# Second expert layer with high and low weights side by side as one 512-column operand

### What is the reference?

```python
# ffn: 8192 tokens, d = 256, H = 1024, 16 experts, cap = 512
buf = jnp.zeros((n_exp, cap, d), x.dtype).at[idx, safe_pos].add(jnp.where(keep[:, None], xf, 0.0))
h = jax.nn.relu(jnp.einsum('ecd,edh->ech', buf, W1) + b1[:, None, :])
y = jnp.einsum('ech,ehd->ecd', h, W2) + b2[:, None, :]
out = y[idx, safe_pos] * gate[:, None]
...
x = x + attn(xn, ...) + ffn(xn, ...)      # x on the right: the layer norm of the input
```

### What was edited?

The high and low parts of the second layer's weights lie next to each other in one tensor, `w2_parts`, chunk by chunk. For each chunk one matmul of 512 columns multiplies the high hidden part by both, high into the first half of a bank and low into the second half; the low hidden part by the high weights is a second matmul of 256 columns into the first half. A tile of slots thus fills a bank, and the four tiles use the two banks in turn. VectorE adds both halves to the result one after the other, and each tile is handed over and given back by itself.

```diff
-        def y_tile(s, last_one):
-            return xt_ps[0][:, 0:C] if last_one and s == S - 1 else y_ps[s // 2][:, s % 2 * C:(s % 2 + 1) * C]
-        def y_ends(s, last_one):
-            return s % 2 == 1 or last_one and s == S - 2
+        def y_tile(s):
+            return y_ps[s % 2]
...
-            w2_hi.append(sb(f"w2_hi{q}", [P, HC, C], F32R))
-            w2_lo.append(sb(f"w2_lo{q}", [P, HC, C], F32R))
+            w2_parts.append(sb(f"w2_parts{q}", [P, HC, 2, C], F32R))
...
-            return w2[:, ks, :], w2_hi[q][:, ks, :], w2_lo[q][:, ks, :]
+            return w2[:, ks, :], w2_parts[q][:, ks, 0, :], w2_parts[q][:, ks, 1, :]
...
             scatter(0)
-            banks = 0
             for s in range(S):
-                if s == 0 or y_ends(s - 1, True):
-                    banks += 1
-                    pool.wait_ge(y_free, 2 * (E - 1) + 2 + banks)
+                pool.wait_ge(y_free, S * (E - 1) + 2 + s + 1)
                 scatter_tile(1, s)
...
                 for s in range(S):
-                    if s % 2 == 0:
-                        pe.wait_ge(y_free, 2 * e + s // 2 + 1)
+                    pe.wait_ge(y_free, S * e + s + 1)
                     rows = slice(s * P, (s + 1) * P)
-                    y = y_tile(s, last_one)
+                    y = y_tile(s)
                     for n in range(HC):
                         if s == 0:
                             pe.wait_ge(h_lo_ready, HC * e + n + 3)
-                        mm(y, hT_hi[:, n, rows], w2_hi[q][:, n, :], start=(n == 0), stop=False)
-                        mm(y, hT_hi[:, n, rows], w2_lo[q][:, n, :], start=False, stop=False)
-                        last = mm(y, hT_lo[:, n, rows], w2_hi[q][:, n, :], start=False, stop=(n == HC - 1))
-                    if y_ends(s, last_one):
-                        last.then_inc(y_done, 1)
+                        mm(y[:], hT_hi[:, n, rows], w2_parts[q][:, n, :, :].rearrange("p a c -> p (a c)"),
+                           start=(n == 0), stop=False)
+                        last = mm(y[:, 0:C], hT_lo[:, n, rows], w2_parts[q][:, n, 0, :], start=False, stop=(n == HC - 1))
+                    last.then_inc(y_done, 1)
...
-                banks = 0
                 for s in range(S):
-                    if s == 0 or y_ends(s - 1, last_one):
-                        banks += 1
-                        dve.wait_ge(y_done, 2 * e + banks)
-                    last = v.scalar_tensor_tensor(res[q][:, s, :], y_tile(s, last_one), record(e, s, 3), res[q][:, s, :],
-                                                  ALU.mult, ALU.add)
-                    if y_ends(s, last_one):
-                        last.then_inc(y_free, 1)
+                    dve.wait_ge(y_done, S * e + s + 1)
+                    for part in range(2):
+                        last = v.scalar_tensor_tensor(res[q][:, s, :], y_tile(s)[:, part * C:(part + 1) * C], record(e, s, 3),
+                                                      res[q][:, s, :], ALU.mult, ALU.add)
+                        if part == 0:
+                            link(last)
+                    last.then_inc(y_free, 1)
                 if not last_one:
-                    dve.wait_ge(y_free, 2 * e + 4)
+                    dve.wait_ge(y_free, S * e + S + 2)
                     v.memset(s1[:, 6, :], 0.0).then_inc(res_ready, 1)
```

More of the change, by code:

```diff
@@ L187, in program @@
         early.close()
-        w1_hi, w1_lo, w2_hi, w2_lo = [], [], [], []
+        w1_hi, w1_lo, w2_parts = [], [], []
         def split_weights(q):
@@ L1177, in _ @@
             with dve.Fori(0, E // 2 - 1) as i:
-                start[0] = base + 2 * i
+                start[0] = base + 2 * (S + 1) * i
                 expert(i, 0)
                 expert(i, 1)
-            assert at[0] == 2
-            start[0] = base + 2 * (E // 2 - 1)
+            assert at[0] == 2 * (S + 1)
+            start[0] = base + 2 * (S + 1) * (E // 2 - 1)
             at[0] = 0
```

### Where does the old version spend its time?

How to read it: one execution, slowest core, us unless ns; L and a number is a source line. 1 busy time by engine, 2 the same in 40 slices (tenths; PEclk the granted TensorE clock), 3 DMA queues, 4 the chain that set the end, 5 groups by cost and what they waited for, 6 DMA issues and landing times.

```text
span 653.5 us, 11441 instructions
## 1 busy us (share of the span) xinstructions
PE 601.0 (92%) x3721; PEld 537.8 (82%) x3721; DVE 411.0 (63%) x885; ACT 318.8 (49%) x512; POOL 372.0 (57%) x409
## 2 busy tenths in 40 slices
PE   6989729999696999999999999999999999999993
PEld 5888628879695787798999899899899989989983
DVE  2997414567962655676677568567666756856741
ACT  1526126013441432368558557756845855775560
POOL 1261750403517565287777777677777777767322
PEclk9988855999978799899999999999999999999997
DMA  7200000456000065536634553562553355266100
GB/s 267 109 1 2 2 1 1 130 182 204 0 0 2 3 199 166 194 103 212 209 112 153 200 163 106 192 199 72 170 200 111 125 196 171 94 201 206 42 27 33
DMA packets 49092, 77.82 MB, mean 119 GB/s; under 512 B 9964, under 2 KB 38267, under 8 KB 48048
## 3 DMA queue, kind: packets, MB, share of 16 engines
q1 hardware_dynamic: 35744, 54.10, 24.8%
q0 software_dynamic: 11264, 23.34, 11.4%
q10 hardware_dynamic: 2064, 0.13, 0.2%
HBM read 62.48 MB, written 17.04 MB: 122 GB/s over the span
## 4 chain that ended last, share of the span: by engine, by line
PE 82%; DVE 9%; issue 6%; DMA 1%; SPq 1%; ACT 0%; POOLq 0%; DVEq 0%
PE bank L702 9%; PE bank L703 9%; PE bank L701 9%; PE bank L683 9%; PE bank L684 9%; PE bank L685 9%; PE bank L524 5%; PE bank L584 4%; PE bank L589 3%; DVE z L900 3%; DVE st L875 3%; PE bank L535 3%; PE bank L585 2%; PE bank L586 2%; PE bank L668 2%
## 5 line engine op out<-in xcount | busy, mean ns | idle before, releaser
L819 ACT ACTIVATE relu<-bank,b1T 128x512 f32<-128x512 f32 x128 | 88.4, 691 | 131.1 <-PE bank L685 116.3
L701 PE MATMUL bank<-w_hi,hT_hi 128*128 128x256 f32 x512 | 146.1, 285 | 0.0
L703 PE MATMUL bank<-w_hi,hT_lo 128*128 128x256 f32 x512 | 144.8, 283 | 0.0
L702 PE MATMUL bank<-w_lo,hT_hi 128*128 128x256 f32 x512 | 144.8, 283 | 0.0
L1039 DVE TENSOR_TENSOR hT_lo<-relu,hT_hi 128x512 fp32r<-128x512 f32 x128 | 88.7, 693 | 85.3 <-ACT hT_hi L820 52.1
L385 POOL DMA_INDIRECT slot_records<-meta,dst x64 | 64.5, 1008 | 79.4 <-DVE meta L977 61.4
L683 PE MATMUL bank<-xnT_hi,w_hi 128*128 128x512 f32 x256 | 100.5, 393 | 1.6 <-DVE xnT_lo L1039 1.6
L684 PE MATMUL bank<-xnT_lo,w_hi 128*128 128x512 f32 x256 | 100.5, 393 | 0.0
L685 PE MATMUL bank<-xnT_hi,w_lo 128*128 128x512 f32 x256 | 100.3, 392 | 0.0
L702 PEld LDWEIGHTS bank<-w_lo,hT_hi 128*128 128x128 f32 x512 | 98.2, 192 | 0.0
L701 PEld LDWEIGHTS bank<-w_hi,hT_hi 128*128 128x128 f32 x512 | 98.2, 192 | 0.0
(11 more groups left out here) (157 smaller groups left out, 1004.5 us busy)
## 6 DMA issues: line engine op xcount, KB each, us to landing
w<-in_L_ffn_W SPq DMA_DIRECT2D x32, 1024.0 KB
xs<-in_L_attn_x SPq DMA_DIRECT2D x8, 1024.0 KB, 8.1
out<-z SPq DMA_DIRECT2D x8, 1024.0 KB, 5.4
b2b<-in_L_ffn_b SPq DMA_DIRECT2D x16, 128.0 KB
slot_records<-meta,dst POOLq DMA_INDIRECT x64
xg<-in_L_attn_x,idx_x POOLq DMA_INDIRECT x64
res<-out,idx_o POOLq DMA_INDIRECT x64
out<-res,idx_o POOLq DMA_INDIRECT x64
```

Source lines behind the costliest of these rows:

```text
L701: mm(y, hT_hi[:, n, rows], w2_hi[q][:, n, :], start=(n == 0), stop=False)
L702: mm(y, hT_hi[:, n, rows], w2_lo[q][:, n, :], start=False, stop=False)
L703: last = mm(y, hT_lo[:, n, rows], w2_hi[q][:, n, :], start=False, stop=(n == HC - 1))
L819: nc.scalar.activation(relu[n % 2][:], h_ps[n % 4][:], ACT.Relu, bias=bias)
```

### How fast was the old version?

| what | value |
|---|---|
| time, median of 3 | 616.88 us |
| span of the profiled execution | 653.5 us |
| TensorE busy | 601.0 us (92%) |
| VectorE busy | 411.0 us (63%) |
| ScalarE busy | 318.8 us (49%) |
| GpSimd busy | 372.0 us (57%) |
| mean granted TensorE clock | 0.933 |
| share of TensorE in the chain that ended last | 82% |

### Did it help?

The kernel now needs 14.8% more time.

The changed kernel takes 709.11 us (median of 4 runs, 707.83 to 709.7) where the kernel before takes 617.18 us beside it: ratio 1.1476, 95% interval 1.1422 to 1.1531, slower by about 92 us.

What follows compares the result with a forecast made beforehand. TensorE was taken to bound the expert stage. A net wait of 3.9 us in each of 15 experts, 58 us, gave 675 us; 30 us of lowered clock brought the forecast to 704 us, range 670 to 735.

Steps and rivals of the forecast that it cites:

- TensorE bounds the experts, and the new operand gains it 0.3 us each: Second layer: TensorE busy without a gap; 96 matmuls, 11.5 us per expert, become 32 pairs, 11.2 us.
- TensorE waits 4.2 us for tile 0's bank, in 15 of 16 experts: Inside each second layer: tile 2, wanted at 521.3, gets tile 0's bank at about 525.5; net 3.9 us per expert.
- Two additions take 0.86 us: VectorE, taking up tile 0's results at 524.58, needs 0.86 us for two additions before the bank comes free.
- The gap lowers the clock, 2 us per expert: TensorE's work behind the wait runs at a lowered clock, estimated at 2 us per expert, 30 us more in all.
- The four more additions lie beside TensorE's work: VectorE's four more additions per expert mostly run beside TensorE work; no time of their own was given.
- The other side: VectorE reaches tile 0's additions by 521 us, TensorE never waits, 16 x 0.3 us gained, 612 us; chance of faster 0.03.

### Why was the prediction right?

The main cause: with one tile per bank and two banks, TensorE has to wait in the middle of each second layer until VectorE has emptied tile 0's bank, and VectorE comes to that only after the next expert's low weights. The trace shows 15 such waits, 62.2 us together, and a granted clock of 0.50 on the work that follows each. With tiles 2 and 3 in banks of their own and all else as changed, the kernel took 610.66 us, where the changed one takes 709.11.

- **TensorE bounds the experts, and the new operand gains it 0.3 us each.** Right. With tiles 2 and 3 in banks of their own, and so without the wait, the period of an expert was 22.98 us, against 23.30 before, and the kernel was 0.8% faster than before. The columns are the same, and 32 matmuls fewer is what is left to save on: the second layer took 11.59 us before and 11.18 to 11.50 us in that run. The Trainium skill ("TensorE: Matmul & The Clock Gate", Back-to-back issue gap) gives the spacing of matmuls taken by themselves, at full clock, as their columns over 2.4 GHz and 2.5 ns; by that, an estimate, 32 fewer matmuls save 0.08 us. The trace has 0.12 us for 256 columns, where 256 over 2.4 GHz is 0.107, and a saving of 0.32; the measurement decides.
- **TensorE waits 4.2 us for tile 0's bank, in 15 of 16 experts.** Right: 15 waits of 4.15 us on average. It could be read from the trace before, since VectorE's additions there began 8.9 us into the layer with no wait ahead of them, and they began 8.9 us into the layer after the change too. An engine that starts a thing late without waiting for it is late by its own order, and it will be as late when somebody begins to depend on it. With tile 0's additions put ahead of the low weights, tile 1's behind the first quarter of them and all else as changed, the kernel took 621.01 us.
- **Two additions take 0.86 us.** Slightly short. In the old kernel the two were independent. Now the second half is added to what the first wrote, VectorE waits for its own operation between them, and the pair takes 1.0 us. It lies inside the wait: with the old single addition and the old three matmuls, but the new hand-over, the wait was 3.38 us and the kernel took 702.38 us.
- **The gap lowers the clock, 2 us per expert.** Right in kind, and in size by some luck: a gap of this kind earlier in the trace before had cost about 4 us, and the half of it was taken without a row that gives it. With the wait filled by 16 unused matmuls the granted clock stayed at 1.00 and the kernel took 676.63 us: the fall of the clock is worth 32 us, or 2.0 us per expert by the periods, 30 us in 15 experts, where 30 us were forecast. The Trainium skill ("TensorE: Matmul & The Clock Gate", HAM oscillation — how this bites in real kernels) describes a matmul loop whose wait comes back in every tile and each time leaves the next work at half rate. The trace agrees: 0.50 behind the waits of the layers looked at, about three microseconds of work in one and five in another.
- **The four more additions lie beside TensorE's work.** Right but for the one that lies in the wait. With banks of their own for tiles 2 and 3 all eight fit, and TensorE stayed busy throughout.

On top of 616.88 us, 58 us of net waiting and 30 us of clock come to 705 us (the prediction says 704), against 709.11 measured. By the periods an expert has 4.4 us of wait and 2.0 us of clock, less 0.3 us gained; the forecast had 4.2, 2.0 and 0.3. The missing 0.2 us of wait per expert are 3 of the missing 4 to 5 us. The other side, VectorE reaching tile 0 in time, did not happen.

### What carries over to other kernels?

Before a buffer is made to turn over faster, look up when its consumer gets to it today, and whether it waits there. If it does not, it is late by its own program order, and that lateness becomes the producer's wait: here 4 us in a layer of 11. Either give the tiles banks that stand free at that time, or move the consumer's work ahead. A wait on TensorE in every round also costs clock, half as much again here.

### What did the runs show of the hardware that was not expected?

A wait of 2.5 us per expert was enough to bring the granted clock down: in the run that put such a wait ahead of tile 0, the granted clock was 0.54 and 0.50 in the two microseconds behind it, and the kernel took 677.77 us, as much as with a wait of over 4 us filled with work (676.63 us). By the periods, 27.31 less 22.98 is 4.3 us, of which the wait is 2.5; most of the other 1.8 us is clock. Eight short transposes stand right ahead of that wait, and no run takes them away.

Adding 16 matmuls of 512 columns per expert whose results nobody reads made the kernel 32 us faster, since they kept the clock up.
